# Cross-attention and experts on one core: the second attention rewritten, with the combine and query stages in its loop

## The chip, the cores and the metric

One core of a Trainium2 chip runs the whole program in one launch. The metric is device time in microseconds of one execution; of several executions the median is given. The five engines are TensorE (PE, with its weight loads as PEld), VectorE (DVE), ScalarE (ACT), GpSimd (POOL) and SyncE (SP), which only issues transfers.

## What is computed

x has 32 batches of 100 rows of 256 columns; the context has 32 batches of 361 rows of 256. Four layers follow each other, each added to x: an attention of 16 heads, eight experts of which each row takes one, an attention of 8 heads of 64 columns, and 32 experts with a shared one. The change lies between the second and the fourth:

```python
    x = x + _L0_ffn_ref(_layernorm(x, axis=-1), L0_ffn_centroids, L0_ffn_w1, ...)
    x = x + _L1_xattn_ref(_layernorm(x, axis=-1), ctx_1024, L1_xattn_Wq, L1_xattn_Wk, L1_xattn_Wv, L1_xattn_Wo, L1_xattn_bo)
    # within _L1_xattn_ref
    q = (x @ Wq).reshape(b, n, HEADS, DIM_HEAD).transpose(0, 2, 1, 3)
    scores = jnp.einsum('bhnd,bhmd->bhnm', q, k) * scale
    attn = jax.nn.softmax(scores, axis=-1)
    out = jnp.einsum('bhnm,bhmd->bhnd', attn, v)
    return out @ Wo + bo
```

## The kernel before

The program is a row of blocks; each writes an instruction list for every engine by hand, with semaphores between engines, and a block begins when the one before it has ended on all engines. x stays in SBUF for the whole program as 100 partitions by 32 batches by 256. Matmuls that need full precision split both factors into a rounded high part and a low rest (float32r) and add three products (`split_product`, L56): high by high, high by low, low by high. The change replaces three blocks:

- `combine_block` (L1828). GpSimd gathers each batch's expert output rows from DRAM by index (L1841), 32 gathers in a row. VectorE weights them and adds them to x (L1855) in four groups of eight batches, and takes statistics of each batch (L1850).
- `queries_block` at level 1 (L92). LayerNorm of all batches (mean and deviation at L177 to L182, normalisation at L188), transposes on TensorE (L246), and the projection of queries in groups of four batches, 400 columns per matmul (L236). All queries stay in SBUF, 128 partitions by 4 by 3200.
- `attention_block` at level 1 (L710). First the weights of K and V are loaded through one buffer and split (L1087 on ScalarE, L935 on GpSimd), and K and V of batch 0 are projected. Then a loop over the batches, and in it a step per head. In a step TensorE does the scores of head h (three products, L1229, listed under L61), the transposes of head h-2's probabilities (L1239), the weighting of V by head h-4's (L1252, 64 streamed columns), and a side task: K or V of the next batch, transposes of the output rows (L1203) or the output projection (L1209). VectorE takes each head's maximum (L1006), ScalarE the exponential with the sum of its row (L1121), VectorE copies the transposed probabilities out of PSUM (L1014). Probabilities are not divided by their sums; the output rows are (L1026, with one reciprocal of all eight sums at L1019). GpSimd spreads the queries over the two head halves of the partitions with zeros (L916) and computes the low parts of queries (L922) and context (L928), and adds the output bias (L933).

SyncE loads one context batch per round (L833). The order of work is that of the lists: an engine that waits holds back all that it has queued behind. The loop of `attention_block` is a real loop over pairs of batches (`peeled`, L44); the first attention, `attention0_block` (L256), is written out for all batches, and weights V in four quarters of 32 output partitions (L632). The first attention, the experts (L1338 and others), the tokens stage and the last experts are not touched.

## Time and profile before

| what | value |
|---|---|
| median of 3 runs | 2848.62 us (2842.1 to 2849.4) |
| the profiled execution | 2847.57 us |
| its span, first to last instruction | 2845.9 us |
| mean granted TensorE clock, as a share of full speed | 0.924 |
| busy share PE, PEld, DVE, ACT, POOL | 86%, 78%, 59%, 39%, 39% |
| instructions | 53551 |

The span is the time between the first and last instruction of the profiled execution; the execution's own time is 1.7 us longer. Busy shares are means over stages with different limits, and TensorE's modelled durations overlap, since matmuls are pipelined. So stages are read in windows of their own. Lines are written L12, tiles by their names without buffer numbers; `<-` stands between what is written and what is read, and an arrow behind a time names what ended the wait.

### The profile page before, as it was taken

The page shows a single profiled execution, that of the slowest core. Times are in us where ns is not written, and L with a number is a line of the kernel's source. Part 1 is how long each engine was busy: PE and PEld are TensorE (multiplying, and loading weights), DVE is VectorE, ACT ScalarE, POOL GpSimd, SP SyncE. Part 2 cuts the span into 40 slices and gives each one's busy share as a digit, 9 for nine tenths or more (in the row PEclk, how much of TensorE's full clock was granted, in tenths as well). Part 3 has the DMA queues.
Part 4 walks back from the last instruction along what each step waited for, and adds up shares of the span by engine and source line. Part 5 has one row for each costly group of instructions (what it writes and reads, how often), then busy time and mean ns, then how long its engine had stood idle before and what let it go on. Part 6 is the DMA issues. An engine that isn't in the chain of part 4 may idle for free. (4 is left out here: it accounts for less than half of the span.)

```text
span 2845.9 us, 53551 instructions
## 1 busy us (share of the span) xinstructions
PE 2455.9 (86%) x18413; PEld 2209.9 (78%) x18413; DVE 1670.9 (59%) x3587; ACT 1099.7 (39%) x2245; POOL 1122.3 (39%) x1060
## 2 busy tenths in 40 slices
PE   4399999995288872699999999935999999999999
PEld 2278888874288871499999999935999999999998
DVE  6477777767266655355555555535555555555555
ACT  1155555553266630144444444312333333333333
POOL 2444444534566653223232332202333333333333
PEclk9599999995699985899999999966999999999999
DMA  3355455523355531100000000030000000000001
GB/s 108 109 115 120 109 118 117 119 63 124 120 191 182 178 112 46 45 17 21 16 21 16 16 21 16 6 94 17 18 17 11 17 17 17 11 17 17 12 16 47
DMA packets 105005, 174.11 MB, mean 61 GB/s; under 512 B 21876, under 2 KB 86204, under 8 KB 99260
## 3 DMA queue, kind: packets, MB, share of 16 engines
q1 hardware_dynamic: 85372, 136.70, 16.8%
q0 software_dynamic: 19520, 35.91, 4.5%
q8 instruction: 70, 1.15, 0.2%
q14 instruction: 43, 0.35, 0.0%
HBM read 109.76 MB, written 26.87 MB: 48 GB/s over the span
## 5 line engine op out<-in xcount | busy, mean ns | idle before, releaser
L2083 POOL TENSOR_TENSOR e_hid_s<-e_hid,e_hid_s 128x512 fp32r<-128x512 f32 (+1 forms) x231 | 271.7, 1176 | 536.8 <-ACT e_hid_s L2143 535.9
L2112 DVE TENSOR_TENSOR e_hid<-e_sg,e_ps_u 128x512 f32<-128x512 f32 (+1 forms) x231 | 145.6, 630 | 385.2 <-ACT e_sg L2136 318.5
L61 PE MATMUL e_ps_g<-all_x_s,e_w_s 128*128 128x512 f32 (+1 forms) x1386 | 325.5, 370 | 31.2 <-POOL e_w_s L2075 31.2
L2096 DVE SCALAR_TENSOR_TENSOR all_acc<-e_ps_d,e_wt,all_acc 128x256 f32<-128x256 f32 x825 | 343.0, 475 | 1.2 <-PE e_ps_d L61 1.2
L61 PEld LDWEIGHTS e_ps_d<-e_w_s,e_hid_s 128*128 128x128 f32 x2475 | 325.2, 190 | 12.3 <-POOL e_hid_s L2083 2.0
L61 PE MATMUL e_ps_d<-e_w_s,e_hid_s 128*128 128x256 f32 x2475 | 332.6, 282 | 1.4 <-POOL e_hid_s L2083 1.4
L61 PE MATMUL e_ps_u<-all_x_s,e_w_s 128*128 128x512 f32 (+1 forms) x1386 | 320.0, 366 | 0.0
L436 DVE TENSOR_REDUCE a_neg_max<-a_ps_e 100x1 f32<-100x361 f32 x512 | 248.1, 526 | 70.5 <-PE a_ps_e L619 69.6
L61 PEld LDWEIGHTS e_ps_g<-all_x_s,e_w_s 128*128 128x128 f32 x1386 | 240.9, 190 | 54.7 <-POOL e_w_s L2075 31.3
L61 PEld LDWEIGHTS e_ps_u<-all_x_s,e_w_s 128*128 128x128 f32 x1386 | 253.4, 188 | 31.7
L1121 ACT ACTIVATE a_prob<-a_ps_s,a_neg_max 100x361 f32<-100x361 f32 x256 | 144.7, 565 | 337.7 <-DVE a_neg_max L1006 337.7
L61 PE MATMUL a_ps_x<-a_ctx_s,a_wk_s 128*128 128x362 f32 x1152 | 242.1, 347 | 26.0 <-POOL a_wv_s L938 19.6
L2143 ACT CAST e_hid_s<-e_hid 128x512 fp32r<-128x512 f32 (+1 forms) x231 | 132.9, 575 | 340.4 <-DVE e_hid L2112 227.7
L61 PE MATMUL a_ps_x<-a_wv_s,a_ctx_s 128*128 128x512 f32 (+2 forms) x1152 | 245.6, 349 | 7.6 <-DVE a_o_row L465 6.5
L922 POOL TENSOR_TENSOR a_qs_s<-a_qm,a_qs_s 128x800 fp32r<-128x800 f32 x32 | 61.3, 1917 | 420.4 <-ACT a_qs_s L1085 420.4
L61 PEld LDWEIGHTS a_ps_x<-a_ctx_s,a_wk_s 128*128 128x128 f32 x1152 | 192.9, 195 | 38.6 <-issue 20.2
L2136 ACT ACTIVATE e_sg<-e_ps_g 128x512 f32<-128x512 f32 (+1 forms) x231 | 127.7, 553 | 241.4 <-PE e_ps_g L61 239.5
L61 PEld LDWEIGHTS a_ps_x<-a_wv_s,a_ctx_s 128*128 128x128 f32 (+1 forms) x1152 | 179.8, 187 | 33.0 <-DVE a_o_row L465 13.8
L521 ACT ACTIVATE a_prob_t<-a_ps_g 128x600 f32<-128x600 f32 x256 | 170.4, 666 | 48.7 <-PE a_ps_g L609 48.7
L1338 POOL TENSOR_TENSOR w_w_s<-w_w,w_w_s 128x1024 fp32r<-128x1024 f32 x74 | 175.0, 2402 | 23.5 <-ACT w_w_s L1332 23.1
L61 PE MATMUL a_ps_s<-a_kt_s,a_qs_s 128*100 128x362 f32 x768 | 177.1, 338 | 0.5 <-ACT a_prob L1121 0.5
L1252 PE MATMUL a_ps_o<-a_v,a_prob_t 128*100 128x64 f32 x1536 | 169.5, 247 | 0.0
(209 smaller groups left out, 4448.0 us busy)
## 6 DMA issues: line engine op xcount, KB each, us to landing
w_w<-in_w SPq DMA_DIRECT2D x40, 1024.0 KB, 6.8
a_ks<-a_kt_s SPq DMA_DIRECT2D x256, 90.2 KB, 3.0
e_w<-in_we SPq DMA_DIRECT2D x33, 384.0 KB, 3.0
a_ctx<-in_ctx POOLq DMA_DIRECT2D x32, 361.0 KB, 3.6
a_ks<-a_kt_s POOLq DMA_DIRECT2D x128, 90.2 KB, 2.9
a_ctx<-in_ctx SPq DMA_DIRECT2D x32, 361.0 KB, 3.4
a_qs<-q_parts SPq DMA_DIRECT2D x96, 100.0 KB, 4.1
q_parts<-q_q_s SPq DMA_DIRECT2D x16, 400.0 KB, 2.5
```

The source lines that it names most:

```text
L61: ins = nc.tensor.matmul(out, x, y, start=first and n == 0, stop=last and n == len(parts) - 1)
L436: nc.vector.tensor_reduce(neg_max[:, b % 2, h:h + 1], ps_e[n % 2][0:S, 0:NK], AX.X, ALU.max, negate=True).then_inc(max_ready, 1)
L521: nc.scalar.activation(prob_t[n % 4][:, :], ps_g[n % 2][:, G_AT:G_AT + GW], ACT.Exp).then_inc(p_ready, 1)
L922: nc.gpsimd.tensor_tensor(qs[p][1][:, :, :], qm[:, :, :], qs[p][0][:, :, :].bitcast(F32), ALU.subtract).then_inc(q_ready, 1)
L1121: nc.scalar.activation(prob[h % 4][:, 0:NK], ps_s[s_bank[h]][0:S, 0:NK], ACT.Exp, bias=neg_max[:, p, h:h + 1], accum_out=row_sum[:, p, h:h ...
L1252: ins = nc.tensor.matmul(ps_o[pv][0:S, hv * VN:(hv + 1) * VN], prob_t[hv % 4][:, kc * S:(kc + 1) * S], v[pv][:, kc, f:f + VN], start=(kc = ...
L1338: tensor_tensor(low, w, high.bitcast(F32), ALU.subtract).then_inc(self.w_low, 1)
L2083: nc.gpsimd.tensor_tensor(hid_s[q][1][:, 0:cols], hid[q][:, 0:cols], hid_s[q][0][:, 0:cols].bitcast(F32), ALU.subtract).then_inc(hid_low, 1)
L2096: nc.vector.scalar_tensor_tensor(acc[:, t, :], ps_d[k][:, 0:D], wt[p][:, t:t + 1], acc[:, t, :], ALU.mult, ALU.add).then_inc(acc_ready, 1)
L2112: nc.vector.tensor_tensor(hid[q][:, 0:cols], sg[q][:, 0:cols], ps_u[q][:, 0:cols], ALU.mult).then_inc(hid_ready, 1)
L2136: nc.scalar.activation(sg[q][:, 0:cols], ps_g[q][:, 0:cols], ACT.Silu).then_inc(s_ready, 1)
L2143: nc.scalar.copy(hid_s[q][0][:, 0:cols], hid[q][:, 0:cols]).then_inc(hid_high, 1)
```

## The change

The three blocks become one, `attention1_block`, written out for all batches. Its loop runs from batch -4 to 32 with eight steps each. Round b does the heads of batch b, K and V of batch b+1, the output projection of batch b-1, and of batch b+4 the gather (issued two rounds before), the combine, statistics, deviation (square root and reciprocal as a power of -0.5 on GpSimd) and LayerNorm; every second round projects the queries of batches b+2 and b+3, 200 columns per matmul.

Scores take two products instead of three. For every head the 128 partitions of one K operand hold the high part of K in the head's own half and the low part in the other (ScalarE writes the high part, VectorE the low one into a tile of its own, and two transfers per piece move it across). The high part of the queries stands in both halves, the low part in the head's own with zeros in the other. GpSimd divides each head's probabilities by their sum before they are transposed (`normalise`), with a reciprocal of one column on VectorE. Weighting holds V and streams the transposed probabilities, so that two heads fill the two halves of the output partitions and the result is already transposed for the output projection. TensorE transposes a head three steps after its scores and weights a pair of heads every second step. Query products and transposed rows use the free columns of the PSUM banks of the probabilities.

```diff
-def attention_block(nc, lvl, x, q_t, ident, heads, ctx_dram, wk_dram, wv_dram, wo_dram, bk_dram, bv_dram,
...
+def attention1_block(nc, x, ident, stats, alpha, slot, ys_dram, ctx_dram, wq_dram, wk_dram, wv_dram, wo_dram, bo_dram):
+    H, DK, NCH = 8, 64, 4
+    STACKED = 16 * 8
+    T_LAG, PV_LAG = 3, 5
+    Q_AT, SCALE = 304, 64 ** -0.5
...
+            def swap_q(b):
+                if b >= 2:
+                    sp.wait_ge(q_high, 4 * (b - 1))
+                sp.wait_ge(qp_ready, NCH * (b // 2 + 1))
+                q = q_t[b // 2 % 2]
+                sp.dma_start(q_sw[b % 2][64:128, :, :], q[0:64, :, of_batch(b)]).then_inc(q_swapped[b % 2], 16)
+                sp.dma_start(q_sw[b % 2][0:64, :, :], q[64:128, :, of_batch(b)]).then_inc(q_swapped[b % 2], 16)
+            def stack_k(b, c):
+                sp.wait_ge(k_low, NCH * b + c + 1)
+                sp.dma_start(ks[b % 2][64:128, c, 0, :].bitcast(F32), kl[0:64, c, :].bitcast(F32)
+                             ).then_inc(k_stacked[b % 2], 16)
+                sp.dma_start(ks[b % 2][0:64, c, 1, :].bitcast(F32), kl[64:128, c, :].bitcast(F32)
+            for b in range(-1, NB):
+                if exists(b + 1):
+                    swap_q(b + 1)
+                if exists(b + 3) and b + 3 >= 2:
+                    sp.wait_ge(ctx_low, b + 2)
+                    load_ctx(b + 3)
+                for c in range(NCH):
+                    if exists(b + 1):
+                        stack_k(b + 1, c)
...
+            def split_q(b):
+                pool.wait_ge(q_high, 4 * b + 2)
+                if b >= 2:
+                    pool.wait_ge(s_done, (b - 1) * H)
+                for y_b in (b + 3, b + 4):
+                    if exists(y_b):
+                        pool.wait_ge(gathered[y_b % 3], 16 * (y_b // 3 + 1))
+                for j in two:
+                    rows = slice(64 * j, 64 * j + 64)
+                    nc.gpsimd.tensor_tensor(halves(ql[b % 2])[rows, :, j, :], q_t[b // 2 % 2][rows, :, of_batch(b)],
+                                            halves(qh[b % 2])[rows, :, j, :].bitcast(F32), ALU.subtract).then_inc(q_low, 1)
+                    pool.wait_ge(q_low, 2 * b + j + 1)
+            def gather(b):
+                if b >= 3:
+                    pool.wait_ge(combined, b - 2)
+                nc.gpsimd.indirect_dma_start(
+                    out=y[b % 3][:, :], out_offset=None, in_=ys_dram,
+                    in_offset=bass.IndirectOffsetOnAxis(ap=slot[:, b:b + 1], axis=0),
+                    bounds_check=SLOTS - 1).then_inc(gathered[b % 3], 16)
+            def invert_deviation(b):
+                pool.wait_ge(var_ready, b + 1)
+                if b >= 2:
+                    pool.wait_ge(xn_ready, b - 1)
+                nc.gpsimd.tensor_tensor(rstd[b % 2][:, :], var[b % 2][:, :], minus_half[:, :], ALU.pow).then_inc(rstd_ready, 1)
+            def normalise(n):
+                b, h = n // H, n % H
+                pool.wait_ge(inv_ready, n + 1)
+                nc.gpsimd.tensor_scalar(prob[n % 6][:, 0:NK], prob[n % 6][:, 0:NK], row_inv[:, b % 2, h:h + 1], None,
+                                        ALU.mult).then_inc(n_ready, 1)
...
+                        normalise(n - 1)
+                    if h == 1 and exists(b + 1):
+                        split_q(b + 1)
+                    if h == 2 and exists(b + 6):
+                        gather(b + 6)
+                    if h == 3 and exists(b + 4):
+                        invert_deviation(b + 4)
+                    if h == 3 and exists(b - 1):
+                        add_bo(b - 1)
+                    if h == 5 and exists(b + 2):
+                        split_ctx(b + 2)
...
+            def invert(n):
+                b, h = n // H, n % H
+                dve.wait_ge(p_ready, n + 1)
+                if n >= 2 * H:
+                    dve.wait_ge(n_ready, n - 2 * H + 1)
+                nc.vector.reciprocal(row_inv[:, b % 2, h:h + 1], row_sum[:, b % 2, h:h + 1]).then_inc(inv_ready, 1)
+            def combine(b):
+                dve.wait_ge(gathered[b % 3], 16 * (b // 3 + 1))
+                nc.vector.scalar_tensor_tensor(x[:, b, :], y[b % 3][:, :], alpha[:, b:b + 1], x[:, b, :], ALU.mult,
+                                               ALU.add).then_inc(combined, 1)
+            def k_lower(b, c):
+                dve.wait_ge(k_high, NCH * b + c + 1)
+                if b >= 1 and c == 0:
+                    dve.wait_ge(k_stacked[(b - 1) % 2], STACKED * ((b - 1) // 2 + 1))
+                nc.vector.tensor_tensor(kl[:, c, :], ps_x[c % 2][:, 0:NKE], ks[b % 2][:, c, 0, :].bitcast(F32),
+                                        ALU.subtract).then_inc(k_low, 1)
...
+            def k_upper(b, c):
+                act.wait_ge(k_done, NCH * b + c + 1)
+                if b >= 2 and c == 0:
+                    act.wait_ge(s_done, (b - 1) * H)
+                nc.scalar.copy(ks[b % 2][:, c, :, :], ps_x[c % 2][:, 0:NKE].unsqueeze(1).to_broadcast([P, 2, NKE])
+                               ).then_inc(k_high, 1)
...
+            def scores(n):
+                b, h = n // H, n % H
+                if h == 0:
+                    pe.wait_ge(k_stacked[b % 2], STACKED * (b // 2 + 1))
+                    pe.wait_ge(q_low, 2 * b + 2)
+                    pe.wait_ge(q_high, 4 * b + 4)
+                if n >= 3:
+                    pe.wait_ge(p_ready, n - 2)
+                for i, q in enumerate((qh, ql)):
+                    ins = nc.tensor.matmul(ps_s[n % 3][0:S, 0:NKE], q[b % 2][:, h, :], ks[b % 2][:, h // 2, h % 2, :],
+                                           start=(i == 0), stop=(i == 1))
+                ins.then_inc(s_done, 1)
+            def project_q(g, c, bank):
+                pe.wait_ge(xt_ready, 2 * g + 2)
+                if c >= 2:
+                    pe.wait_ge(qp_ready, NCH * g + c - 1)
+                for k in range(DC):
+                    ins = nc.tensor.matmul(bank[:, Q_AT:Q_AT + 2 * S], wq[:, k, c * P:(c + 1) * P],
+                                           xg[g % 2][:, k, :, :].rearrange("p b s -> p (b s)"), start=(k == 0),
+                                           stop=(k == DC - 1))
+                ins.then_inc(qp_done, 1)
+            def transpose(n):
+                pe.wait_ge(n_ready, n + 1)
...
+            def weighted(n):
+                b, p = n // H, n % H // 2
+                if p == 0:
+                    pe.wait_ge(v_ready, KC * (b + 1))
+                    if b >= 1:
+                        pe.wait_ge(o_ready, b)
+                pe.wait_ge(t_ready, n + 2)
+                for kc in range(KC):
+                    rows = min(P, NK - kc * P)
+                    for j in two:
+                        ins = nc.tensor.matmul(ps_v[64 * j:64 * j + DK, p * S:(p + 1) * S],
+                                               v[b % 2][0:rows, kc, (2 * p + j) * DK:(2 * p + j + 1) * DK],
+                                               prob_t[(n + j) % 4][0:rows, kc * S:(kc + 1) * S],
+                                               start=(kc == 0), stop=(kc == KC - 1))
+                ins.then_inc(pv_done, 1)
...
+            pe.wait_ge(w_low, 2)
+            for b in range(-4, NB + 1):
                 for h in range(H):
+                    n = b * H + h
+                    if head_exists(n):
+                        scores(n)
+                    bank = ps_p[(n - T_LAG) % 2]
+                    bank_free(min(n - T_LAG, NB * H - 1))
+                    if h < NCH and group_exists(b):
+                        project_q(b // 2 + 1, h, bank)
+                    if h in (4, 5) and group_exists(b):
+                        pe.wait_ge(qp_ready, NCH * (b // 2 + 1) + h - 1)
+                    if h == 5 and exists(b + 4):
+                        transpose_normed(b + 4, bank)
+                    if h == 7 and exists(b + 4):
+                        pe.wait_ge(xt_ready, b + 5)
+                    if head_exists(n - T_LAG):
+                        transpose(n - T_LAG)
+                    if h % 2 == 1 and head_exists(n - PV_LAG):
+                        weighted(n - PV_LAG)
+                    if h < NCH and exists(b + 1):
+                        project_k(b + 1, h)
+                    if h == 4 and exists(b - 1):
+                        project_out(b - 1)
+                    if h >= 5 and exists(b + 1):
+                        project_v(b + 1, h - 5)
...
-def combine_block(nc, x, stats, alpha, slot, ys_dram):
...
-            combine_block(nc, x, stats, alpha, slot, ys_dram)
-        with ExitStack() as c:
-            q_t = Memory(nc, c, "l1").sb("q_t", [P, 4, T])
-            queries_block(nc, 1, x, q_t, ident, 4, a["wq1"], None, 64 ** -0.5, None, None, stats, None)
-            attention_block(nc, 1, x, q_t, ident, 8, a["ctx"], a["wk1"], a["wv1"], a["wo1"], None, None, a["bo1"],
-                            a["hmask"], None, None, None)
+        attention1_block(nc, x, ident, stats, alpha, slot, ys_dram, a["ctx"], a["wq1"], a["wk1"], a["wv1"], a["wo1"],
+                         a["bo1"])
         acc = m.sb("acc", [P, TT, D])
```

## Rows read from the trace of the kernel before

**Rows 1.** Windows: stretch, us, busy us of PE, PEld, DVE, ACT, POOL; PEclk, DMA, GB/s.

```profile
1058.00:1210.00 152.00, 65.02 (x234) 40.85 (x235) 59.78 (x174) 18.27 (x44) 49.69 (x46) 0.71 0.16 46
1308.00:1514.90 206.90, 206.90 (x1501) 192.03 (x1500) 120.00 (x260) 89.49 (x230) 63.99 (x71) 1.00 0.06 18
```

**Rows 2.** Timeline (start us, us, engine, line): first gather on GpSimd, first score on TensorE.

```profile
1058.12 1.15 POOL L1841 DMA_INDIRECT cb_y<-sorted_out,r_slot  x1 [4.94 <-PEq L1831]
...
1210.11 0.66 PE L61 MATMUL a_ps_s<-a_kt_s,a_qs_s 128*100 128x362 f32 x3
```

**Rows 3.** The timeline of TensorE, one batch of the second attention.

```profile
1494.25 1.89 PE L1209 MATMUL a_ps_x<-a_wo,a_o_t 128*100 128x256 f32 x8
...
1500.58 0.65 PE L61 MATMUL a_ps_s<-a_kt_s,a_qs_s 128*100 128x362 f32 x3
1501.07 0.42 PE L1239 MATMUL a_ps_p<-all_ident,a_prob 100*128 100x100 f32 x3
1501.33 0.66 PE L1252 MATMUL a_ps_o<-a_v,a_prob_t 128*100 128x64 f32 x6
1501.80 1.23 PE L61 MATMUL a_ps_x<-a_ctx_s,a_wk_s 128*128 128x362 f32 x6
...
1507.73 0.51 PE L1203 MATMUL a_ps_x<-all_ident,a_o_row 100*128 100x100 f32 x4
1508.02 1.64 PE L61 MATMUL a_ps_x<-a_wv_s,a_ctx_s 128*128 128x512 f32 x6
...
1514.92 1.89 PE L1209 MATMUL a_ps_x<-a_wo,a_o_t 128*100 128x256 f32 x8
```

**Rows 4.** The timeline of TensorE in the first attention: weighting, and what follows.

```profile
400.80 0.72 PE L632 MATMUL a_ps_v<-a_prob_t,a_v 128*32 128x100 f32 x24
401.46 0.57 PE L619 MATMUL a_ps_e<-a_ks,a_qs 96*100 96x362 f32 x2
```

**Rows 5.** The timeline of TensorE in the queries stage: four groups of columns.

```profile
1151.73 5.56 PE L236 MATMUL q_ps_q<-q_xg,q_wq 128*128 128x400 f32 x16
```

**Rows 6.** Groups of VectorE by line, in the ten batches: count | busy us, mean ns.

```profile
L1006 DVE TENSOR_REDUCE a_neg_max<-a_ps_s 100x1 f32<-100x361 f32 x80 | 42.1, 526 | 0.6
L1014 DVE COPY a_prob_t<-a_ps_p 128x300 f32<-128x300 f32 x80 | 36.8, 460 | 0.0
...
L1019 DVE RECIPROCAL a_row_inv<-a_row_sum 100x8 f32<-100x8 f32 x10 | 1.9, 193 | 0.0
```

**Rows 7.** Groups by line and shape of the whole span, VectorE, ScalarE, GpSimd.

```profile
L445 DVE CAST a_m<-a_neg_max 100x8 fp32r<-100x8 f32 x64 | 50.7, 792 | 2.2
...
L1855 DVE SCALAR_TENSOR_TENSOR all_x<-cb_y,r_alpha,all_x 100x256 f32<-100x256 f32 x32 | 14.9, 470 | 35.1 <-DMA cb_y<-sorted_out,r_slot 35.1
...
L502 ACT CAST a_ctx_s<-a_ctx 128x724 fp32r<-128x724 f32 x32 | 25.5, 795 | 16.5 <-DVE a_v L424 16.5
...
L366 POOL TENSOR_TENSOR a_ctx_s<-a_ctx,a_ctx_s 128x724 fp32r<-128x724 f32 x32 | 55.9, 1748 | 0.5
...
L159 POOL TENSOR_TENSOR q_q_s<-q_q_g,q_one 128x800 fp32r<-128x800 f32 x8 | 12.6, 1579 | 56.7 <-DVE q_q_g L200 56.7
```

**Rows 8.** DMA issues by line: count, KB each, median us to landing.

```profile
a_ks<-a_kt_s SPq DMA_DIRECT2D x256, 90.2 KB, 3.0
```

**Rows 9.** Groups of ScalarE by line, in the ten batches.

```profile
L1121 ACT ACTIVATE a_prob<-a_ps_s,a_neg_max 100x361 f32<-100x361 f32 x80 | 45.2, 565 | 106.6 <-DVE a_neg_max L1006 106.6
...
L1121 ACT ACTIVATION_READ_ACCUMULATOR a_prob<-a_ps_s,a_neg_max 100x1 f32 x80 | 15.4, 193 | 0.0
```

**Rows 10.** The timeline of the second attention's start: SyncE, GpSimd, TensorE.

```profile
1178.94 0.34 SPq L840 DMA_DIRECT2D a_w_raw<-in_wk  x1
...
1195.06 2.34 POOL L938 TENSOR_TENSOR a_wv_s<-a_w_raw,a_wv_s 128x1024 fp32r<-128x1024 f32 x1 [2.87 <-ACT a_wv_s L1090]
...
1197.65 3.96 PE L61 MATMUL a_ps_x<-a_ctx_s,a_wk_s 128*128 128x362 f32 x12 [19.59 <-POOL a_wv_s L938]
```

**Rows 11.** One line, L445, on VectorE: count and duration min/median/max.

```profile
L445 DVE CAST a_m<-a_neg_max x64: 170/172/2074, 138.1 to 631.0; 100x8 fp32r<-100x8 f32 x64
```

More of the change, by code:

```diff
@@ new lines, in attention1_block, with exists, head_exists, group_exists @@
+        gathered = [m.sem(f"gathered{j}") for j in three]
+        ctx_loaded = [m.sem(f"ctx_loaded{j}") for j in two]
+        k_stacked = [m.sem(f"k_stacked{j}") for j in two]
+        q_swapped = [m.sem(f"q_swapped{j}") for j in two]
+        CLEARED = 10
+        block = ctx.enter_context(nc.Block())
+        def exists(b):
+            return 0 <= b < NB
+        def head_exists(n):
+            return 0 <= n < NB * H
+        def group_exists(b):
+            return b % 2 == 0 and exists(b + 2)
@@ L957, in _ @@
-            peeled(nc.gpsimd, NB, batch)
+            pool.wait_ge(loaded, 48)
+            for b in range(-4, NB + 1):
+                for h in range(H):
+                    n = b * H + h
+                    if head_exists(n - 1):
+                        normalise(n - 1)
[9 more added lines that the diff above has]
+                        split_ctx(b + 2)
@@ L1052, in batch, with reduce @@
-            def batch(b, half, p):
-                for h in range(H):
-                    step(b, half, p, h)
-            peeled(nc.vector, NB, batch)
-            for h in range(OP_STEP + 2 + EVAC_LAG):
-                step(NB, NB // 2, 0, h)
+            def reduce(n):
+                b, h = n // H, n % H
+                dve.wait_ge(s_done, n + 1)
+                nc.vector.tensor_reduce(neg_max[:, b % 2, h:h + 1], ps_s[n % 3][0:S, 0:NK], AX.X, ALU.max,
+                                        negate=True).then_inc(max_ready, 1)
@@ L1059, in _ @@
         @block.scalar
         def _(act):
-            act.wait_ge(loaded, LOADED)
-            act.wait_ge(cleared, CLEARED)
-            def evac_k(b, p, c):
-                act.wait_ge(k_done, b * nch + c + 1)
-                if stack and (not isinstance(b, int) or b >= 1):
-                    act.wait_ge(k_stored, b * 32)
-                bank = ps_x[next(k for _, kind, i, k in tasks if kind == "K" and i == c)]
-                if bk_dram is not None:
-                    ins = nc.scalar.activation(kt[p][0][:, c, :], bank[:, 0:NKE], ACT.Identity, bias=bk[:, c:c + 1])
-                else:
-                    ins = nc.scalar.copy(kt[p][0][:, c, :], bank[:, 0:NKE])
-                ins.then_inc(k_hi, 1)
@@ L1142, in batch, with split_w, split_ctx @@
-            def batch(b, half, p):
-                for h in range(H):
-                    step(b, half, p, h)
-            peeled(nc.scalar, NB, batch)
-            for h in range(OT_STEP + 1):
-                step(NB, NB // 2, 0, h)
+            def split_w(w_s, sem):
+                act.wait_ge(sem, 16)
+                nc.scalar.copy(w_s[0][:, :, :], w_raw[:, :, :]).then_inc(w_high, 1)
+            def split_ctx(b):
+                act.wait_ge(ctx_loaded[b % 2], 16 * (b // 2 + 1))
+                if b >= 2:
+                    act.wait_ge(v_done, KC * (b - 1))
+                nc.scalar.copy(ctx_s[b % 2][0][:, :, :], ctx_t[b % 2][:, :, :]).then_inc(ctx_high, 1)
@@ new lines, in k_upper, with own_q @@
+            def k_upper(b, c):
[4 more added lines that the diff above has]
+                               ).then_inc(k_high, 1)
+            def own_q(b):
+                act.wait_ge(qp_ready, NCH * (b // 2 + 1))
+                if b >= 2:
+                    act.wait_ge(s_done, (b - 1) * H)
+                for j in two:
+                    rows = slice(64 * j, 64 * j + 64)
+                    nc.scalar.copy(halves(qh[b % 2])[rows, :, j, :], q_t[b // 2 % 2][rows, :, of_batch(b)]
+                                   ).then_inc(q_high, 1)
@@ L1177, in project_k, with project_out @@
                 ins.then_inc(k_done, 1)
-            def project_v(p, kc, bank):
+            def project_out(b):
+                pe.wait_ge(o_ready, b + 1)
+                if exists(b + 2):
+                    pe.wait_ge(k_low, NCH * (b + 2) + 3)
+                for c in range(NCH):
+                    ins = nc.tensor.matmul(ps_x[0][0:S, 0:D], o_t[:, c, :], wo[:, c, :], start=(c == 0),
+                                           stop=(c == NCH - 1))
+                ins.then_inc(out_done, 1)
```

695 lines of the change are left out of this document (221 added, 474 removed).

## The prediction

> **What bounds the kernel now.** I read the windows by stage first. Between 1058 and 1210 us TensorE is busy 65 us of 152, at a mean granted clock of 0.71; in ten batches of the second attention it is busy for the whole 206.9 us at clock 1.00 [rows 1]. The reader is to see two different limits. The first stretch is a row of stages that wait for each other: gather and combine, then LayerNorm and queries, then weights and K and V of the first batch. It runs from the first gather at 1058.12 to the first score product at 1210.11 [rows 2]. The second stretch is TensorE's alone, while in the same ten batches VectorE is busy 120.0, ScalarE 89.5 and GpSimd 64.0 us.
>
> Modelled matmul durations overlap, so they don't add up. I take start-to-start differences, called slots, from TensorE's timeline of one batch. A batch is 20.67 us (output projection to output projection, 1494.25 to 1514.92). In it a head's three score matmuls hold 0.49, its three transposes 0.26, its six weighting matmuls 0.47; the four transposes of the output rows hold 0.29 [rows 3].
>
> **The change, part by part.** *Scores.* Two matmuls of 362 columns in place of three: 0.49/3 = 0.163 off per head, 1.31 per batch [rows 3]. The bounds are zero, if something else paced the heads, and 1.31.
>
> *Weighting.* The present form streams V (64 columns) past the probabilities: 8 x 0.47 = 3.76 per batch [rows 3]. The new form holds 64 columns of V and streams 100 query columns into one half of the output partitions, two heads side by side. No row shows two halves. The nearest is the first attention, where 24 instructions of 32 held and 100 streamed columns, over four quarters, hold 0.66 (400.80 to 401.46) [rows 4]: six per quarter. The new group of two heads has 12 over two halves, again six per part, with the same streamed columns; so I take 0.66 per pair, 2.64 per batch. Bounds: 0.33 per pair if only the number of instructions counts (12 x 0.66/24), and 1.32 if the halves don't overlap, because an instruction then holds its part for 4 x 0.66/24 = 0.11. Per batch that is 1.32 to 5.28, against 3.76 a change of -2.44 to +1.52, taken -1.12.
>
> *Output.* The weighted sums now come out transposed, so the row division and the four transposes go: -0.29.
>
> *Queries.* They move into the loop, for two batches at a time. Sixteen matmuls of 400 columns hold 5.56, 0.348 each [rows 5]; of 200 columns I estimate half, 0.174. Sixteen per two batches are 1.39 per batch. Two transposes of normalised rows add half of 0.29, 0.15.
>
> So TensorE's batch becomes 20.67 - 1.31 - 1.12 - 0.29 + 1.39 + 0.15 = 19.49. K, V, output projection and the transposes of probabilities stay.
>
> *Does another engine become later than 19.49?* VectorE, with nothing taken off its 12.0 per batch [rows 1], gains eight single-column reciprocals at no more than 0.19 = 1.52, combine, statistics and normalisation at 0.47 each, two small instructions at 0.19, and three PSUM copies of 200 columns, below 0.46 each, estimated 0.35 [rows 6, 7]: 12.0 + 1.52 + 1.41 + 0.38 + 1.05 = 16.4. ScalarE, with nothing taken off and eight more instructions at the 0.80 of a 724-element cast, stays under 9.0 + 6.4 = 15.4 [rows 1, 7]. GpSimd gets the normalisation of probabilities: 361 elements at 1579/800 ns are 0.71, at 1748/724 ns 0.87; eight are 5.7 to 7.0 [rows 7]. Two query splits of 400 elements (0.97 each), the context split 1.75, the bias add of 256 (0.62), a gather 1.15 and a power of one column (0.2, estimated) bring 11.4 to 12.7 [rows 2, 7]. SyncE issues eleven transfers per batch instead of one, at 0.3 to 0.6 each some 5 us. The last K piece is stacked after step 4 of 8 and lands 3.0 later [rows 8]; three steps of 2.4 follow before the next batch's first score, so I cost it nothing, and 1 us or more per batch if steps shrank below 1.3.
>
> *New waits on TensorE* (query copies in steps 2 to 5, normalised rows in step 5) hold back the score matmuls queued behind them, for which VectorE and then ScalarE wait; what they wait for was started a step earlier, and a step lasts 2.4.
>
> *The chain of one head* is new in shape: score 0.33, maximum 0.53, exponential 0.57 + 0.19, reciprocal 0.19, GpSimd 0.71 [rows 6, 7, 9], with about 0.1 per handover (estimate) 3.0 us; the transposes come three steps later, 3 x 19.49/8 = 7.3 us. Queued behind the longest neighbours (a V copy on VectorE 0.7, estimated; a K copy on ScalarE 0.80; GpSimd's two query splits 1.9) it is 6.4. That still fits, by little. For single steps where it doesn't I add 0.3 per batch: 19.79, a gain of 0.88 per batch, 28 us over 32.
>
> *The stretch before the first score.* Weights stay serial: today from the stage's first issue at 1178.94 to the end of the V-weight split at 1195.06 + 2.34 it is 18.5 us [rows 10]; the first two gathers lie under it, and ScalarE's table load for the square root goes, which was hidden. Then the loop runs four rounds without heads. Two rounds of combine, statistics, deviation, normalisation, transposes and copy are about eight short instructions (0.2 to 0.5) with handovers, 3.5 each: 7.0. The first group of queries is sixteen matmuls at half the columns and half the clock, 5.6. A third normalisation, and the context split queued behind it on GpSimd, about 2. K and V of batch 0 as today, 1197.65 to 1210.11 [rows 2, 10], 12.5; K stacking (two issues and 3.0) lies under V. Sum 45.6: the first score at 1103.7, 106.4 earlier. Bounds: 36 if the rounds hide under the weights, 62 if each round waits 4 us for a landing.
>
> *The end.* One more handover through GpSimd and a lag of three instead of two: +1.5.
>
> Sum: 106.4 + 28 - 1.5 = 133 us. The profiled execution took 2847.57 (span 2845.9 and 1.7 around it), 1.05 below the median of 2848.62; 2847.57 - 133 is about **2715 us**.
>
> **A rule that speaks against it.** In the first attention a VectorE cast of 100x8 takes 0.172 us at the median but up to 2.07, with a mean of 0.79 [rows 7, 11], while GpSimd's instructions of up to 1.75 run beside it; VectorE sometimes waits for a whole GpSimd instruction. The Trainium skill, SBUF — State Buffer, "Who interferes with whom", says that a VectorE copy, cast or scalar operation from and to SBUF, or one with two SBUF inputs, shares a pair of ports with GpSimd, and that the later of the two is blocked for the other's whole instruction. By that rule the trace agrees in the size of the wait; how often it falls in the new loop no row shows. My sum has no such term. Its effect is the first rival.
>
> **The rivals.** *VectorE sets the pace.* Three instructions per batch are exposed (combine, the epsilon add, the normalisation), and the change puts some 12 us of GpSimd work beside them. At the cast's mean excess, 0.79 - 0.17 = 0.62, VectorE has 16.4 + 1.9 = 18.3, under 19.49; with 15% of idle gaps, in an in-order queue that waits for four engines, 21.0 per batch, 1.25 over mine: +40, **2755**. For it: 1.2 us of slack. Against it: most of its time is in instructions that read PSUM, and I took nothing off.
>
> *The halves don't overlap.* Weighting at 5.28 instead of 2.64 per batch: +84, **2799**. For it: no row has halves. Against it: quarters do overlap [rows 4].
>
> *The head chain is not covered: slower than before.* Its place is GpSimd, between reciprocal and transposes. If the chain outlasts three steps, the step is a third of it. The saved start is given back at a batch of 20.67 + (106.4 - 1.5)/32 = 23.95 us, a step of 2.99, a chain of 9.0. With a normalisation of 2.2 instead of 0.71 and a context split queued ahead on top of the 6.4, the chain is 6.4 + 1.5 + 1.75 = 9.7, a step of 3.22, a batch of 25.7: 2715 + 32 x 5.9 = **2904**. Against it: two rows price the normalisation at 0.71 to 0.87.
>
> *The fusion shortens the start less than it says.* If the rounds wait for their gathers, the start takes 62 instead of 45.6: **2731**, inside the forecast's own range.
>
> **How the numbers follow.** The forecast has 0.70 (own range 2680 to 2750: weighting at 1.32 per batch is -42, a start of 62 is +16, waits of 0.9 instead of 0.3 per batch +19), VectorE 0.18, no overlap 0.08, the uncovered chain 0.04. The range 2680 to 2780 holds the first two, with something over for VectorE, and leaves out about 0.15. What a measurement can tell from no change is 0.3%, 8.5 us. Slower by more than that is the uncovered chain alone, 0.04; within it 0.01, between the cases; faster 0.95.
>
> **What would show it.** Right: the first score near 1104 and a period near 19.8; TensorE busy throughout at clock 1.00; 12 weighting instructions in 0.66; two score matmuls in 0.33; a normalisation on GpSimd near 0.7. Wrong: TensorE waiting for VectorE's copies, a weighting slot of 1.3, TensorE waiting for GpSimd's normalisation, a first score after 1120. The number falls if the period exceeds 21.

## The result, and the profile after

The changed kernel takes **2763.9 us** (median of 4 runs, 2757.8 to 2767.6) against 2847.4 in the runs beside it: a ratio of 0.9705, 95% interval 0.9685 to 0.9725. That is 84 us less. The forecast was 2715, its range 2680 to 2780: the direction and the range held, the number was 49 us too low. The range held by the room that it left for the rival on VectorE: the forecast's own range, 2680 to 2750, did not.

| what | before | after |
|---|---|---|
| profiled execution / span, us | 2847.57 / 2845.9 | 2767.59 / 2765.9 |
| mean granted TensorE clock | 0.924 | 0.928 |
| busy share PE, PEld, DVE, ACT, POOL | 86, 78, 59, 39, 39% | 86, 77, 62, 42, 50% |
| instructions | 53551 | 52487 |
| first score product, us | 1210.11 | 1105.63 |
| one batch, output projection to output projection, us | 20.67 | 21.57 (mean of 24) |

The windows by stage of the changed kernel; columns: stretch, length, busy us (instructions) of PE, PEld, DVE, ACT and POOL, granted clock, DMA share, GB/s. They answer to [rows 1]; the last three are a closer look, for further down.

```profile
core 0: us, PE busy (x) PEld busy (x) DVE busy (x) ACT busy (x) POOL busy (x), PEclk, DMA share, GB/s
1058.00:1105.00 47.00, 18.77 (x64) 16.06 (x65) 14.67 (x42) 10.01 (x13) 20.98 (x19) 0.60 0.40 116
1105.00:1210.00 105.00, 97.13 (x681) 82.95 (x680) 67.97 (x190) 53.99 (x124) 74.46 (x66) 0.95 0.27 65
1210.00:1310.00 100.00, 95.24 (x701) 80.89 (x700) 68.90 (x192) 54.10 (x127) 72.68 (x65) 0.98 0.27 67
1310.00:1410.00 100.00, 93.67 (x669) 78.81 (x668) 64.89 (x177) 48.87 (x115) 73.01 (x65) 0.97 0.27 67
...
1396.00:1399.00 3.00, 1.57 (x8) 1.00 (x6) 1.06 (x2) 0.64 (x1) 2.95 (x5) 1.00 0.53 130
1399.00:1401.00 2.00, 1.60 (x18) 1.39 (x19) 1.70 (x6) 1.18 (x3) 2.00 (x2) 0.90 0.25 52
1401.00:1404.00 3.00, 3.00 (x9) 2.28 (x9) 0.13 (x1) 0.00 (x0) 2.17 (x2) 0.50 0.00 0
```

The start is as forecast: heads run 104.5 us earlier, in a stretch where before there were only preparations [rows 2]. The loop is not. TensorE, which before was busy for all of it, now stands for 4 to 6 of 100 us and its clock is below 1.00; GpSimd is busy for 73 of 100. The waits of TensorE from 1105 to 1790 us (what waits, for what; us in all, times, longest) name the place:

```profile
PE a_ps_p L1101 <- DVE a_xn L942: 26.9, 14, 3.2
PE a_ps_p L1118 <- POOL a_prob L865: 7.4, 20, 0.7
```

It is the transposes of the normalised rows, once in two batches. The timeline of all engines from step 2 to step 5 of such a batch shows who is late (start, duration, engine, line; in brackets the idle time before it and what ended it):

```profile
1357.17 0.36 PE L1101 MATMUL a_ps_p<-all_ident,a_xn 100*128 100x100 f32 x2 [1.82 <-DVE a_xn L942]
...
1358.38 1.66 PE L61 MATMUL a_ps_x<-a_wv_s,a_ctx_s 128*128 128x512 f32 x6
...
1391.47 2.16 POOL L844 TENSOR_TENSOR a_ql<-a_q_t,a_qh 64x400 fp32r<-64x400 f32 x2
...
1392.08 0.42 PE L1118 MATMUL a_ps_p<-all_ident,a_prob 100*128 100x100 f32 x3
...
1392.35 0.15 DVE L936 TENSOR_SCALAR a_var<-a_mv 100x1 f32<-100x1 f32 x1
...
1392.43 0.74 PE L1132 MATMUL a_ps_v<-a_prob_t,a_v 128*64 128x100 f32 x12
...
1393.10 1.27 PE L61 MATMUL a_ps_x<-a_ctx_s,a_wk_s 128*128 128x362 f32 x6
...
1393.73 1.19 POOL L865 TENSOR_SCALAR a_prob<-a_prob,a_row_inv 100x361 f32<-100x361 f32 x1
...
1395.07 0.45 PE L1118 MATMUL a_ps_p<-all_ident,a_prob 100*128 100x100 f32 x3 [0.37 <-POOL a_prob L865]
1395.11 1.16 POOL L851 DMA_INDIRECT a_y<-sorted_out,all_slot  x1 [0.19 <-issue]
...
1396.32 1.22 POOL L865 TENSOR_SCALAR a_prob<-a_prob,a_row_inv 100x361 f32<-100x361 f32 x1
...
1397.24 0.32 PE L1088 MATMUL a_ps_s<-a_ks,a_ql 128*100 128x362 f32 x1
...
1397.50 0.57 POOL L860 TENSOR_TENSOR a_rstd<-a_var,a_minus_half 100x1 f32<-100x1 f32 x1
...
1398.05 0.71 POOL L869 TENSOR_TENSOR all_x<-all_x,a_bo 100x256 f32<-100x256 f32 x1
1398.11 1.14 DVE L942 TENSOR_SCALAR a_xn<-all_x,a_mv,a_rstd 100x256 f32<-100x256 f32 x1 [1.94 <-POOL a_rstd L860]
...
1399.40 0.36 PE L1101 MATMUL a_ps_p<-all_ident,a_xn 100*128 100x100 f32 x2 [1.83 <-DVE a_xn L942]
...
1400.61 2.93 PE L61 MATMUL a_ps_x<-a_wv_s,a_ctx_s 128*128 128x512 f32 x6
```

The variance is ready at 1392.50. GpSimd takes the power that needs it (L860) at 1397.50, behind the query split, two normalisations of probabilities and a gather. VectorE stands 1.94 us, its normalisation then takes 1.14 beside the bias add, and TensorE stands 1.83. From start to start the wait costs a little more: the last score product ahead of it holds TensorE for 2.16 (1397.24 to 1399.40), and such a product holds 0.17 where nothing waits, so 1.99 are lost. The V product that follows takes 2.93 here, at the lower clock level: from 1401 to 1404 the granted clock is 0.50 (the last window above).

The first two rows are the same place 42 us earlier: the same wait, and a V product of 1.66 behind it. So output projections start 19.1 us apart where neither the wait nor query products lie between them, and 23.04 or 24.57 where both do; the 1.53 between these two is the fall of the clock, in 8 of 13 pairs.

### The profile page after: what moved, and what is told of

Same layout as the page of the kernel before. It is cut to its first block and busy times, and to the rows that moved or that the text cites. A ratio compares the mean times of both kernels' runs of the same rounds, so it can differ in the third digit from the quotient of the medians.

```text
span 2765.9 us, 52487 instructions
## 1 busy us (share of the span) xinstructions
PE 2392.1 (86%) x18157; PEld 2116.1 (77%) x18157; DVE 1702.3 (62%) x3875; ACT 1162.9 (42%) x2307; POOL 1390.2 (50%) x1255
## 5 line engine op out<-in xcount | busy, mean ns | idle before, releaser
L865 POOL TENSOR_SCALAR a_prob<-a_prob,a_row_inv 100x361 f32<-100x361 f32 x256 | 310.2, 1213 | 180.1 <-DVE a_row_inv L913 175.4
L61 PE MATMUL a_ps_x<-a_wv_s,a_ctx_s 128*128 128x256 f32 (+3 forms) x1152 | 259.2, 363 | 6.4 <-DVE a_o_row L465 6.4
L905 DVE TENSOR_REDUCE a_neg_max<-a_ps_s 100x1 f32<-100x361 f32 x256 | 135.6, 530 | 180.5 <-PE a_ps_s L1088 179.3
L373 POOL DMA_DIRECT2D a_qs<-a_mt x128 | 66.1, 521 | 221.8 <-ACT a_mt L515 221.6
```

The lines of the kernel that those rows point to most:

```text
L61: ins = nc.tensor.matmul(out, x, y, start=first and n == 0, stop=last and n == len(parts) - 1)
L865: nc.gpsimd.tensor_scalar(prob[n % 6][:, 0:NK], prob[n % 6][:, 0:NK], row_inv[:, b % 2, h:h + 1], None, ALU.mult).then_inc(n_ready, 1)
L905: nc.vector.tensor_reduce(neg_max[:, b % 2, h:h + 1], ps_s[n % 3][0:S, 0:NK], AX.X, ALU.max, negate=True).then_inc(max_ready, 1)
```

## The experiments

My theory was that GpSimd's queue is late with the power, and that the wait and the lower clock behind it are the missing time. The main rival was that GpSimd or VectorE is too full over the whole pair of batches, so that any wait removed comes back elsewhere. A second theory was about TensorE's own work: its transposes hold 0.20 us ahead of a K product and 0.35 (1392.08 to 1392.43 above) ahead of a weighting in 64-column halves. All ratios are to the kernel before.

| run | us | ratio, 95% interval | batches, us |
|---|---|---|---|
| changed kernel | 2763.9 | 0.9705 (0.9685 to 0.9725) | 23.04 or 24.57, 19.09 |
| normalised rows one step later | 2735.5 | 0.9617 (0.9602 to 0.9631) | 21.36, 20.06 |
| the same, context split later | 2721.7 | 0.9564 (0.9546 to 0.9582) | 21.31, 18.85 |
| gather behind the power | 2720.4 | 0.9552 (0.9539 to 0.9566) | 21.25, 18.94 |
| the same, query split later | 2705.0 | 0.9503 (0.9489 to 0.9518) | 21.02, 18.38 |
| half the normalising on ScalarE | 2745.9 | 0.9651 (0.9637 to 0.9664) | 22.85 or 24.4, 18.80 |
| two pairs at a time | 2734.6 | 0.9606 (0.9593 to 0.9619) | 22.39, 18.57 |
| both GpSimd moves and two pairs | 2695.4 | 0.9468 (0.9454 to 0.9481) | 20.40, 18.15 |
| the same, query split ahead of context split | 2696.5 | 0.9467 (0.9455 to 0.9480) | 20.34, 18.15 |
| four pairs at a time | 2726.5 | 0.9573 (0.9560 to 0.9586) | 21.42, 19.17 |
| the same, query split ahead | 2708.4 | 0.9515 (0.9502 to 0.9528) | 20.28, 19.12 |

### The gather behind the power

```diff
 (GpSimd's loop)
-    if h == 2 and exists(b + 6):
-        gather(b + 6)
     if h == 3 and exists(b + 4):
         invert_deviation(b + 4)
...
+    if h == 4 and exists(b + 6):
+        gather(b + 6)
```

> Only the gather's issue on GpSimd (1.16 us) moves, from step 2, ahead of the power, to step 4, behind the power and the bias. Theory (the order of GpSimd's queue makes the power late): the power ends 1.16 us earlier in every batch, the wait at the transposes of the normalised rows falls from about 1.85 to about 0.7 us per two batches, which is 17 us; with fewer falls of the clock up to 30; so 2734 to 2747. Rival (the normalised rows are late through VectorE, whose own instruction is stretched, and not through the queue): under 5 us less, the transposes' wait stays at 24 us or more.

Measured: 2720.4, 43 us less, more than the theory's best case. The waits of TensorE, 1105 to 1740 us:

```profile
PE a_ps_p L1118 <- POOL a_prob L865: 7.5, 20, 0.7
PE a_ps_p L1101 <- DVE a_xn L942: 1.7, 1, 1.7
PE a_ps_v L1132 <- DVE a_prob_t L919: 1.5, 2, 0.8
```

One issue of 1.16 us, moved by two steps, takes away 25 of the 26.9 us. I expected 0.7 of each wait to stay. The timeline of such a batch shows what became of it:

```profile
1333.63 0.33 PE L1088 MATMUL a_ps_s<-a_ks,a_ql 128*100 128x362 f32 x1
...
1334.33 0.45 PE L1118 MATMUL a_ps_p<-all_ident,a_prob 100*128 100x100 f32 x3 [0.37 <-POOL a_prob L865]
...
1335.32 0.58 POOL L860 TENSOR_TENSOR a_rstd<-a_var,a_minus_half 100x1 f32<-100x1 f32 x1
...
1335.93 0.81 DVE L942 TENSOR_SCALAR a_xn<-all_x,a_mv,a_rstd 100x256 f32<-100x256 f32 x1 [0.50 <-POOL a_rstd L860]
...
1336.52 0.33 PE L1088 MATMUL a_ps_s<-a_ks,a_ql 128*100 128x362 f32 x1
...
1336.89 0.36 PE L1101 MATMUL a_ps_p<-all_ident,a_xn 100*128 100x100 f32 x2
```

The power starts 0.99 after the transposes of the head (1334.33 to 1335.32), and 2.43 in the changed kernel (1395.07 to 1397.50): it is 1.44 earlier, the gather and the gaps around it. VectorE's normalisation takes 0.81 beside the same bias add, and 1.14 there, another 0.33. Together that is 1.77 of the 1.99; the last 0.21 stay (1336.52 to 1336.89 instead of 0.17), too short to be listed. The clock is 1.00 in every window of the loop from 1210 on. The theory holds. The rival, that VectorE's stretched instruction and not the queue makes the rows late, has 0.33 of the 1.77.

### The normalised rows one step later, and what held VectorE

```diff
-    if h == 4:
+    if h == 5:
         layer_norm(b + 4)
-    if h == 5:
+    if h == 6:
         copy_normed(b + 4, bank)
...
-    if h == 5 and exists(b + 4):
+    if h == 6 and exists(b + 4):
         transpose_normed(b + 4, bank)
...
```

> The normalised rows are made on VectorE at step 5 instead of 4 and transposed on TensorE at step 6 instead of 5, so that the power on GpSimd has one step (about 2.5 us) more. Theory (GpSimd is late with the power, TensorE stands at the transposes of the normalised rows for about 1.85 us once in two batches, and in some 6 of 10 of those the granted clock then falls and costs 1.5 more): the wait of the transposes on the normalised rows falls from 26.9 us to under 5, two batches take 40.3 us instead of 43.05, and the kernel 41 us less, about 2723. Rival (GpSimd or VectorE is too full over the whole pair of batches, so the same time is waited for at another place): under 15 us less, 2750 or more, with a new wait of 1 to 2 us for an n_ready or a t_ready in the odd batches.

Measured: 2735.5, 28 us less, between the two. The old wait is gone (1.3 us are left of 26.9), and a new one of 1.05 stands in the other batches. Its timeline:

```profile
1406.55 1.19 POOL L865 TENSOR_SCALAR a_prob<-a_prob,a_row_inv 100x361 f32<-100x361 f32 x1 [0.48 <-DVE a_row_inv L913]
...
1406.74 2.84 DVE L942 TENSOR_SCALAR a_xn<-all_x,a_mv,a_rstd 100x256 f32<-100x256 f32 x1
...
1407.70 1.73 POOL L827 TENSOR_TENSOR a_ctx_s<-a_ctx,a_ctx_s 128x724 fp32r<-128x724 f32 x1
...
1409.50 0.41 DVE L975 TENSOR_TENSOR all_x<-a_ps_x,all_x 100x256 f32<-100x256 f32 x1
...
1409.68 0.36 PE L1101 MATMUL a_ps_p<-all_ident,a_xn 100*128 100x100 f32 x2 [1.05 <-issue]
```

VectorE's normalisation, 0.405 at its shortest in the changed kernel, lasts 2.84 here, until 0.15 after GpSimd's two instructions back to back have ended. The next run moved only the second of these.

```diff
-    if h == 5 and exists(b + 2):
+    if h == 6 and exists(b + 2):
         split_ctx(b + 2)
```

> As the run with the normalised rows one step later (2735.5 us; there VectorE's normalising took 2.84 us beside one normalise of 1.19 and the context split of 1.73 on GpSimd), and GpSimd's split of the context moved from step 5 to step 6. Theory (VectorE's instruction cannot go on while GpSimd works on the on-chip memory, and ends when GpSimd's queue has a gap): the instruction ends with the one normalise, at 1.1 to 1.3 us, the wait of about 1.05 us on TensorE behind it (13.6 us in all) goes, and the kernel takes 17 us less or so, 2718 to 2724. Rival (the instruction is long by itself at that place, or waits for its inputs): it stays at over 2.3 us and the time within 5 us of 2735.

Measured: 2721.7, the time that the theory gave. The instruction became shorter than its 1.1 to 1.3. All of them (min, median, max ns), and one beside the same normalise:

```profile
L942 DVE TENSOR_SCALAR a_xn<-all_x,a_mv,a_rstd x32: 408/527/1797, 1071.9 to 1653.1; 100x256 f32<-100x256 f32 x32
...
1433.22 1.20 POOL L865 TENSOR_SCALAR a_prob<-a_prob,a_row_inv 100x361 f32<-100x361 f32 x1 [0.50 <-DVE a_row_inv L913]
1433.41 0.52 DVE L942 TENSOR_SCALAR a_xn<-all_x,a_mv,a_rstd 100x256 f32<-100x256 f32 x1
```

Its median is 1876 ns in the run before. Nothing of VectorE's own was changed, so its length is set by what GpSimd has queued beside it: with the split right behind the normalise it takes 2.84, without 0.52. The theory's reason does not come out, though. VectorE starts 0.19 after the normalise in both runs, and here it has ended at 1433.93, 0.49 before the normalise does (1434.42). The Trainium skill, SBUF — State Buffer, "Who interferes with whom", says that the one that comes later is blocked for the other's whole instruction. The trace agrees only in part: VectorE waited for a split that began 0.96 after it, and did not wait for a normalise that began 0.19 before it. Which of GpSimd's instructions hold VectorE up, and when, stays open.

### The query split later

```diff
-    if h == 1 and exists(b + 1):
-        split_q(b + 1)
...
-    if h == 4 and exists(b + 6):
-        gather(b + 6)
     if h == 5 and exists(b + 2):
         split_ctx(b + 2)
+    if h == 6 and exists(b + 1):
+        split_q(b + 1)
+    if h == 7 and exists(b + 6):
+        gather(b + 6)
```

> As the run with the gather behind the power (2720.4 us; batches of 21.25 with the projection of queries and 18.93 without), and GpSimd's split of the queries moved from step 1 to step 6 with the gather behind it at step 7. Theory (the 0.36 us that TensorE still waits for a normalised head at the transposes of step 4 of each batch without query work is the split of 2.1 us ahead of that head in GpSimd's queue): those batches take 18.57, the others 21.25, and the kernel 5 to 6 us less, about 2715. Rival (the queue is merely shifted, and the same wait appears at steps 0 to 2 of the next batch): within 2 us of 2720.

Measured: 2705.0, 15 us less than with the gather alone, three times the theory's gain. The window and the wait:

```profile
1410.00:1510.00 100.00, 100.00 (x752) 86.55 (x751) 70.69 (x203) 56.20 (x130) 79.80 (x71) 1.00 0.30 72
```

```profile
PE a_ps_p L1118 <- POOL a_prob L865: 1.3, 3, 0.7
...
1320.46 0.33 PE L1088 MATMUL a_ps_s<-a_ks,a_ql 128*100 128x362 f32 x1
1320.63 0.42 PE L1118 MATMUL a_ps_p<-all_ident,a_prob 100*128 100x100 f32 x3
```

TensorE is busy for the whole window at clock 1.00 again, as before the change [rows 1], and the listed wait for normalised heads went from 7.5 to 1.3. The theory priced that wait too low, because a listed wait counts from the modelled end of the matmul before it. From start to start, the score product ahead of those transposes held 0.70 with the gather alone (1333.63 to 1334.33) and holds 0.17 here: 0.53 a batch and not 0.36. In the other batches (counted from output projection to output projection) the unlisted 0.21 at the normalised rows goes as well. Over 31 batches the two make some 12 us, and the rounds up to the first output projection are 3 us shorter. In the profiled executions the first output projection comes 10 us earlier (1123.9 for 1133.7), but 7 of these lie ahead of the block, whose first transfer is issued at 1054.44 for 1061.33; this start lies between 1053.4 and 1061.3 in the eleven traces, and is not the edit's. GpSimd is busy for 79.8 of 100 us, more than the 73 of the changed kernel: it was not too full, only in the wrong order. The main rival falls.

### Half the normalising on ScalarE

```diff
...
+    nc.scalar.activation(prob[n % 6][:, 0:NK], prob[n % 6][:, 0:NK], ACT.Copy,
+                         scale=row_inv[:, b % 2, h:h + 1]).then_inc(n_readys[1], 1)
...
```

> The normalising of every odd head moves from GpSimd (1.21 us each) to ScalarE, where the exponential of the same 361 columns takes 0.56. Theory (GpSimd's queue is what is late): GpSimd is relieved of 4.9 us a batch, one normalising less stands ahead of the power, the wait at the transposes of the normalised rows falls from 26.9 us to about 10 in all and the waits of 0.35 us for normalised heads go in half the heads; 25 to 40 us less, 2725 to 2740. Rival (ScalarE, busy 49 to 54 of 100, becomes late with exponentials or K copies): ScalarE's waits take it back, 2755 or more.

Measured: 2745.9, 18 us less, under the theory's 25. The wait for normalised heads, 5.8 us from 1105 to 1740 in the changed kernel, is not in this run's list, but this one stayed:

```profile
PE a_ps_p L1110 <- DVE a_xn L943: 24.2, 14, 2.8
```

Split, gather and one normalisation still stand ahead of the power, so taking three tenths of its work off GpSimd (a window's 73 us became 51) helped less than moving one instruction. ScalarE was not late, so the rival's reason was wrong as well.

### Two and four pairs at a time

```diff
...
-    if h % 2 == 1 and head_exists(n - PV_LAG):
+    if h % 4 == 3 and head_exists(n - PV_LAG):
+        weighted(n - PV_LAG - 2)
         weighted(n - PV_LAG)
```

> Two head pairs are weighted one after the other at steps 3 and 7 (eight transposed blocks instead of four are kept) instead of one pair at each odd step, so that TensorE goes into and out of the 64-column halves twice a batch instead of four times. Theory (the transposes' slot is 0.35 us where the halves follow and 0.20 where K follows, so going into the halves costs 0.15): 0.3 us a batch less, 10 us in all, 2754. Rival (the 0.15 is a wait for the transposed block and not the change of shape): no change within 3 us, the slot of the second pair being no shorter than that of the first.

Measured: 2734.6, 29 us less, three times the theory's 10. TensorE's timeline:

```profile
1389.03 0.42 PE L1118 MATMUL a_ps_p<-all_ident,a_prob 100*128 100x100 f32 x3
1389.38 1.26 PE L1132 MATMUL a_ps_v<-a_prob_t,a_v 128*64 128x100 f32 x24
1390.57 1.68 PE L61 MATMUL a_ps_x<-a_wv_s,a_ctx_s 128*105 128x512 f32 x6
```

Twenty-four instructions hold 1.19 (1389.38 to 1390.57), twelve held 0.67 (1392.43 to 1393.10 above). So twelve alone hold 0.52, and 0.15 is paid at the end of each block beside the 0.15 ahead of it: 0.30 for a block, 0.60 a batch for two blocks fewer. A pair of batches fell from 23.04 + 19.09 to 22.39 + 18.57, 0.59 a batch without the falls of the clock. The rival, a wait for the transposed block, falls. The Trainium skill, TensorEngine Tiling (Array Packing), "Key Properties", says that a change of the tiling mode drains TensorE. The trace fits that, with a fixed 0.30 for each block; that a drain is its cause is not shown. The other 10 us or so are the clock (8 falls of 1.53 in the changed kernel): it is 1.00 in all windows from 1210, although TensorE's wait for the normalised rows is still 26.9 us in 14 places, as in the changed kernel.

With both GpSimd moves:

> The gather at step 7, the split of the queries at step 6 and two head pairs weighted at a time. Theory (the changes of shape cost TensorE 0.15 us going into the halves and 0.15 coming out, 0.3 for each block of weighting, and nothing else waits): 0.59 us a batch less than with the two GpSimd moves alone, batches of 20.66 and 17.98, 18 to 19 us less: about 2696. Rival (with GpSimd's lateness gone VectorE or GpSimd sets the pace): batches of 19 us or more without query work, 2705 or more.

Measured: **2695.4**, the fastest, 152 us under the kernel before and 69 under the changed one. Batches fell by 0.62 and 0.23: the one with queries as the theory says, the other keeps only 0.23 of 0.59. The 0.36 that it lacks are one wait for a normalised head, listed with 0.16 to 0.20: the score product ahead of it holds about 0.53 instead of 0.17. So the forecast of 2696 was met by luck: the two GpSimd moves alone came out 10 us lower than it assumed (2705.0 for 2715), and the step from there is 10 us and not 18 to 19. Then the rest of the way:

```diff
...
-    if h % 4 == 3 and head_exists(n - PV_LAG):
-        weighted(n - PV_LAG - 2)
-        weighted(n - PV_LAG)
+    if h == 3 and head_exists(n - PV_LAG):
+        for p in range(4):
+            weighted(n - PV_LAG - 6 + 2 * p)
```

> As the run with the three edits, but all four head pairs weighted in one block at step 3 (twelve transposed blocks kept). Theory: one change of shape less in each batch, 0.30 us, 9 to 10 us less than with two pairs at a time, about 2687. Rival (a block of 2.2 us on TensorE, with K and queries behind it in the same step, leaves ScalarE and VectorE without scores, which they make good too late): no gain on the three edits, new waits of TensorE at step 4 or 5.

Measured: 2726.5, 31 us worse. It was neither theory nor my rival:

```profile
1388.65 2.29 PE L1132 MATMUL a_ps_v<-a_prob_t,a_v 128*64 128x100 f32 x48
1390.87 1.26 PE L61 MATMUL a_ps_x<-a_ctx_s,a_wk_s 128*128 128x362 f32 x6
...
1399.07 1.61 PE L61 MATMUL a_ps_x<-a_wv_s,a_ctx_s 128*105 128x512 f32 x6
1399.55 2.15 POOL L844 TENSOR_TENSOR a_ql<-a_q_t,a_qh 64x400 fp32r<-64x400 f32 x2
...
1401.81 0.38 PE L1088 MATMUL a_ps_s<-a_ks,a_qh 128*100 128x362 f32 x1 [1.13 <-issue]
```

The price of the blocks holds: forty-eight instructions hold 2.22 (1388.65 to 1390.87), four times 0.52 and 0.14. But steps 4 to 7 became shorter, and the first score of the next batch waits for the query split (it ends at 1401.70), which the run with the later query split had moved to step 6. Turned round:

```diff
-    if h == 5 and exists(b + 2):
-        split_ctx(b + 2)
-    if h == 6 and exists(b + 1):
+    if h == 5 and exists(b + 1):
         split_q(b + 1)
+    if h == 6 and exists(b + 2):
+        split_ctx(b + 2)
```

> As the run with four head pairs at a time (2726.5 us, where TensorE stood 1.15 us at the first score of each batch until GpSimd's split of the queries ended), with the split of the queries at step 5 and that of the context behind it at step 6. Theory (the block of four was right about TensorE, and only the order in GpSimd's queue took it back): the wait at the first score goes, 31 times 1.15 is 36 us, about 2690. Rival (the context split, now the later one, is what the K product of step 0 waits for): 2715 or more, with a wait of about 1 us one product later.

Measured: 2708.4. The wait at the first score is gone, about half of it is back at two others (TensorE's waits, 1105 to 1740 us):

```profile
PE a_ps_p L1118 <- POOL a_prob L865: 13.5, 19, 1.2
PE a_ps_x L61 <- POOL a_ctx_s L827: 9.6, 15, 0.8
```

Here the rival's mechanism is real: with even shorter steps GpSimd's order no longer suffices. The same order with two pairs at a time:

> As the run with the three edits (2695.4 us; there the split of the queries ended 0.14 us ahead of the first score), with the same order on GpSimd: queries' split at step 5, context's split at step 6. Theory (nothing waits for either split there, TensorE is the bound): 2692 to 2698. Rival (0.2 us a batch were still waited for at the first score): 2689 or less.

Measured: 2696.5, as the theory had it; the two orders can't be told apart with two pairs.

## Why the prediction was right, and where it was not

*The stretch before the first score: right.* 1103.7 forecast, 1105.63 measured. The 104.5 us that it gives are more than the whole gain. Its terms, from 1058.12 on: weights 17.3 (forecast 18.5), two rounds 7.1 (7.0), queries 4.9 (5.6), the third normalisation and context split 3.7 (2), K and V of batch 0 14.5 (12.5). Errors in both directions partly cancel.

*Scores, weighting, output, queries: right within 0.2 us a batch.* Two score matmuls hold 0.33, twelve halves 0.67 (taken 0.66), four query matmuls 0.67 (taken 4 x 0.174 = 0.70). In the run where nothing waits a batch is 19.70 on average; the sum said 19.49. That the twelve halves met 0.66 is in part luck: they hold 0.52 and 0.15 for the change of shape, which was not in my sum by name, and no run shows how much of such a change the 0.66 of the first attention's quarters holds.

*The step that failed* is "what they wait for was started a step earlier, and a step lasts 2.4", with the 0.3 us for single steps where the chain doesn't fit. Two prices under it were wrong: GpSimd's normalisation of 361 columns, taken at 0.71 between 0.71 and 0.87, takes 1.19 at the median (1.21 on average), and the power, estimated at 0.2, takes 0.58. So GpSimd's batch is 8 x 1.21 + 2 x 1.04 + 1.73 + 0.72 + 1.16 + 0.58 = 16.0 us and not 11.4 to 12.7. That alone still fits in 19.7. What failed is that I summed GpSimd by batch and did not set its queue out step by step: in a batch whose steps 1 to 3 have no query products the power comes 5.0 us after its variance.

*The sum, corrected.* The forecast had the start 106.4 us shorter and the rest, from the first score to the last instruction of the attention, 26.5 shorter. The start gave 104.5; the rest became 23 longer (681.7 for 658.7). Two batches took 43.14 against a forecast of 39.58, 3.56 more, in start-to-start times. TensorE's own work is twice 19.70 and not twice 19.49, which is 0.42. The waits are 1.99 for the normalised rows, 0.53 for a normalised head and about 0.2 for the normalised rows of the other batch, 2.7 where the sum had 0.6: 2.1 of the 3.56. The fall of the clock, 1.53 in 8 of 13 pairs, is 0.94. About 0.1 is left. Over 32 batches 3.56 would make 57 us; the last four batches, without queries or rows to normalise, are shorter than a forecast batch and give some 7 us back.

*The rivals.* "VectorE sets the pace" was nearest in time (2755), and its mechanism is half true: GpSimd stretches VectorE's normalisation, 1.14 for 0.41 in the batches that wait. But VectorE was not the bound; it waits for the power. "The halves don't overlap" did not happen, and "the fusion shortens the start less" did not: the start took 47.5, near the 45.6 and not 62. "The head chain is not covered" happened at one step in two batches, for 0.53; its normalisation came out at 1.2, on the way to the 2.2 that the rival needs. Of the signs of being right the first score, the halves and the two score products came; a period near 19.8, a TensorE busy throughout at clock 1.00 and a normalisation near 0.7 did not. My own sign of failure, a period above 21, is what happened.

## What to carry to other kernels

A busy share says whether an engine can do its work, not whether it does the urgent piece in time. When work is moved into an in-order queue, write the queue out step by step for the shortest steps, and put what another engine is waiting for ahead of what nobody needs yet: here moving two items within one queue was worth 59 us, and taking half of the normalising off that engine 18. After an edit that shortens steps, look again at what was placed just in time.

## What the runs showed of the hardware

- VectorE's normalisation from SBUF to SBUF (100x256) takes 0.405 us at its shortest, 2.84 where a normalise and the context split stood back to back on GpSimd, and 0.52 beside the same normalise when the split came a step later.
- Going into and out of matmuls on 64-column halves costs TensorE 0.30 us a block: blocks of 12, 24 and 48 instructions hold 0.67, 1.19 and 2.22, 0.52 for each twelve and 0.15 once, and the transposes ahead of a block hold 0.35 instead of 0.20.
- A wait that the profile lists with 0.37 us cost TensorE 0.53 from start to start, and one listed with 1.83 cost 1.99.
- GpSimd's cost is not only by column: the product with one factor per row takes 1.19 us for 361 columns, the query split 1.04 for 400, the power of a single column 0.58.
- The same wait in the same place sometimes lowers the clock and sometimes doesn't. In the changed kernel the V product behind the normalised rows takes 2.93 at 1400.61, after a wait of 1.83, and 1.66 at 1358.38, after one of 1.82. With two pairs weighted at a time the clock fell after the first of these waits, of 3.20 (0.66 from 1112 to 1120), and after none of the 13 of 1.82 (1.00 in every window from 1130 on). What decides it was not tried and stays open.
